# Order of the last norm's deviation, the token product, a gate, a mean and one GpSimd addition in a four-stage transformer block

## The diff under test

GpSimd: the sum for D's norm goes ahead of low part 0, and the addition x + x1 (`b_xx`) goes from behind the recurrence's difference (`a_d2`, after low part 15) to ahead of low part 8. ScalarE: `rstd3` goes ahead of second-layer Gelu tiles 4 and 5. VectorE: the last step of the recurrence's output is cut off and done behind gate 0 of the next block. TensorE: D's mean goes ahead of k0, the variance product in h3 stands after 12 products instead of 16, and the next chunk's token product stands behind y3 instead of y5.

```diff
--- before.py
+++ after.py
@@ -648,11 +648,11 @@
                             eng.tensor_tensor(st[:, i % RING], st[:, i % RING], pieces[i][1], ALU.subtract).then_inc(w_lo, 1)
                 if A:
                     a_sum(*a)
-                lows(n, 0, 1)
-                if B:
-                    b_sum(*b)
                 if D:
                     d_sum(*d)
+                lows(n, 0, 1)
+                if B:
+                    b_sum(*b)
                 lows(n, 1, 2)
                 if B:
                     b_sum_sq(*b)
@@ -669,11 +669,11 @@
                 lows(n, 6, 8)
                 if A and more(n):
                     g_modes(n + 1, 1)
+                if B:
+                    b_xx(*b)
                 lows(n, 8, 16)
                 if A:
                     a_d2(*a)
-                if B:
-                    b_xx(*b)
                 lows(n, 16, 18)
                 if B:
                     b_sum3(*b)
@@ -929,14 +929,10 @@
                         c_gelu(n - 2, 2, m)
                 if B:
                     b_sq3(*b)
-                if Cc:
-                    for m in range(4, 6):
-                        c_gelu(n - 2, 2, m)
-                if B:
                     b_rstd3(*b)
                 if Cc:
                     tables(GELU)
-                    for m in range(6, 8):
+                    for m in range(4, 8):
                         c_gelu(n - 2, 2, m)
 
             straight(stages)
@@ -1251,6 +1247,8 @@
                 after(eng, a_act, "thy1", n)
                 after(eng, a_vec, "n1", n)
                 eng.scalar_tensor_tensor(cur(e1[:, 1]), cur(e1[:, 1]), 1.0, cur(e2[:, 1]), ALU.add, ALU.mult).then_inc(*a_vec.step("n2"))
+
+            def wkv_val(n, p):
                 after(eng, a_vec, "n2", n)
                 eng.scalar_tensor_tensor(cur(e1[:, 1]), cur(e1[:, 1]), 0.5, cur(vw[:]), ALU.mult, ALU.add).then_inc(*a_vec.step("y"))
 
@@ -1393,6 +1391,7 @@
                 first, second = (isinstance(n, int) and n == i for i in range(2))
                 gates(0)
                 if B:
+                    wkv_val(*b)
                     wkv_res(*b)
                 if isinstance(n, int) and n == CH:
 
@@ -1709,7 +1708,7 @@
                 for q, (o, w, x, c) in enumerate(todo[:-1]):
                     if i == 0 and q < 2 * FT and q % 2 == 0:
                         after(eng, c_pool, f"l{8 + c}", n)
-                    if q == 2 * FT and between:
+                    if q == 12 and between:
                         between()
                     mm(o, w, x, q == 0, False, skip_group_check=True)
                 if lows:
@@ -1749,11 +1748,12 @@
                         for step in steps:
                             {"w": c_w, "k": c_k, "h": c_h, "y": c_y}[step[0]](n - 2, int(step[1]), lows)
 
-                ffn("w0", "w1", "w2", "k0")
-                if B:
-                    b_mean(*b)
+                ffn("w0", "w1", "w2")
                 if D:
                     d_mean(*d)
+                ffn("k0")
+                if B:
+                    b_mean(*b)
                 ffn("w3", "k1", "w4")
                 if B:
                     b_var(*b)
@@ -1802,11 +1802,11 @@
                     c_h(n - 2, 3, lows, (lambda: b_var3(*b)) if B else None)
                 elif B:
                     b_var3(*b)
-                ffn("y3", "y4", "y5")
+                ffn("y3")
                 if A and more(n):
                     a_tok(n + 1, 0)
                     a_tok(n + 1, 1)
-                ffn("y6", "y7")
+                ffn("y4", "y5", "y6", "y7")
 
             a_tok(0, 0)
             a_tok(0, 1)
```

More of the change, by code:

```diff
@@ L650, in stages @@
                     a_sum(*a)
+                if D:
+                    d_sum(*d)
                 lows(n, 0, 1)
@@ L653, in stages @@
                     b_sum(*b)
-                if D:
-                    d_sum(*d)
                 lows(n, 1, 2)
@@ L1750, in ffn @@
                             {"w": c_w, "k": c_k, "h": c_h, "y": c_y}[step[0]](n - 2, int(step[1]), lows)
-                ffn("w0", "w1", "w2", "k0")
+                ffn("w0", "w1", "w2")
+                if D:
+                    d_mean(*d)
+                ffn("k0")
                 if B:
                     b_mean(*b)
-                if D:
-                    d_mean(*d)
                 ffn("w3", "k1", "w4")
```

## What the kernel has to compute

```python
h = tok(x)                               # state-space kernel: 2 Re(sum over 64 modes of C B dA^l)
# attn(h): RWKV time mix and channel mix
k, v, r = split(LN(h) @ W_tm)            # each mixed with the previous position
y = wkv(w, u, k, v)                      # recurrence over positions, log-sum-exp
x1 = h + sigmoid(r) * y
xn = LN(x1)
x2 = x1 + sigmoid(mix(xn)) * (square(relu(mix(xn @ W_cm))) @ W_cp)
h = LN(h + x2)
# ffn(h)
g = silu(h @ W_1 * s1) * (h @ W_2 * s2)
g = gelu(g @ W_h1 * sh1)
g = gelu(g @ W_h2 * sh2)
h = LN(h + g @ W_3 * s3)
```

## Baseline

| what | before |
|---|---|
| time, median of 3 | 2433.27 us (2432.51 to 2434.87) |
| the profiled execution's own time | 2436.08 us |
| its span in the profile | 2434.3 us |
| TensorE busy | 2273.8 us (93%) |
| VectorE busy | 1728.6 us (71%) |
| ScalarE busy | 1457.3 us (60%) |
| GpSimd busy | 1058.8 us (43%) |
| granted TensorE clock, mean | 0.96 |
| chain that ended last | PE 63%, VectorE 18%, issue 10%, GpSimd 6%, ScalarE 3% |
| ScalarE table loads (L692) | 295, 1283 ns each, 378.5 us |
| Ln and Exp of the deviation (L743, L745) | 0.48 and 0.42 us |

### Its profile

One profiled execution on the slowest core, in us unless ns is written; L12 is line 12 of the kernel. 1 busy time (PEld: TensorE's weight loads), 2 busy tenths in 40 slices (PEclk: granted clock), 3 DMA queues, 4 the chain that ended last, 5 costly groups with the idle time before them and its releaser, 6 DMA issues.

```text
span 2434.3 us, 41488 instructions
## 1 busy us (share of the span) xinstructions
PE 2273.8 (93%) x15268; PEld 2110.6 (87%) x15268; DVE 1728.6 (71%) x3259; ACT 1457.3 (60%) x2705; POOL 1058.8 (43%) x1298
## 2 busy tenths in 40 slices
PE   8358999999999999999999999999999999999997
PEld 4348999899999998999998999999989999999887
DVE  4777777777777777777777777777777777777631
ACT  7334655665666566666655665666566666655644
POOL 1223444444454444445444444454454445444433
PEclk9568999999999999999999999999999999999998
DMA  8012111110111111111111110111111011111100
GB/s 241 26 41 75 34 41 46 48 46 24 48 39 39 43 48 48 30 41 42 39 41 47 48 43 28 48 39 39 44 48 48 29 42 40 37 44 40 40 22 10
DMA packets 145119, 110.39 MB, mean 45 GB/s; under 512 B 59920, under 2 KB 137872, under 8 KB 144912
## 3 DMA queue, kind: packets, MB, share of 16 engines
q1 hardware_dynamic: 141744, 96.13, 13.6%
q10 hardware_dynamic: 3168, 11.54, 1.5%
HBM read 95.05 MB, written 12.58 MB: 44 GB/s over the span
## 4 chain that ended last, share of the span: by engine, by line
PE 63%; DVE 18%; issue 10%; POOL 6%; ACT 3%; DMA 0%; POOLq 0%; DVEq 0%; ACTq 0%
PE wide L1503 33%; PE bank L1503 30%; DVE e L1213 4%; POOL ha L619 4%; DVE kk L1297 3%; DVE kk L1300 3%; DVE mw L1210 2%; DVE e L1229 1%; DVE Vt L1162 1%; DVE t L1225 1%; DVE V L1158 1%; POOL t L571 1%; ACT e L778 1%; ACT gt L852 1%; ACT e L780 1%
## 5 line engine op out<-in xcount | busy, mean ns | idle before, releaser
L619 POOL TENSOR_TENSOR ha<-gt,ha 128x256 fp32r<-128x256 f32 x512 | 434.6, 857 | 801.9 <-ACT gt L852 456.5
L1503 PE MATMUL wide<-ha,W_h 128*128 128x256 f32 x4096 | 546.5, 286 | 7.6 <-POOL ha L619 7.4
L1503 PE MATMUL wide<-hb,W_h 128*128 128x256 f32 x4096 | 546.8, 289 | 2.8 <-POOL hb L619 2.8
L1503 PEld LDWEIGHTS wide<-hb,W_h 128*128 128x128 f32 x4096 | 514.8, 190 | 12.1 <-POOL hb L619 3.7
L1503 PEld LDWEIGHTS wide<-ha,W_h 128*128 128x128 f32 x4096 | 508.8, 188 | 18.1 <-POOL ha L619 13.3
L692 ACT ACT_TABLE_LOAD x295 | 378.5, 1283 | 5.2
L1503 PE MATMUL bank<-hx,W 128*128 128x256 f32 x2048 | 324.1, 308 | 16.4 <-DVE hx L1327 9.8
L1503 PEld LDWEIGHTS bank<-hx,W 128*128 128x128 f32 x2048 | 291.1, 208 | 27.4 <-DVE hx L1327 10.0
L852 ACT ACTIVATE gt<-wide,prm 128x256 f32<-128x256 f32 x512 | 255.9, 500 | 26.8 <-POOL ha L619 26.7
L1503 PE MATMUL bank<-kk,wcs 128*128 128x256 f32 x1024 | 248.6, 386 | 11.1 <-DVE kk L1300 7.4
L1503 PE MATMUL bank<-xn,wcs 128*128 128x256 f32 x1024 | 243.1, 380 | 0.0
(11 more groups left out here) (233 smaller groups left out, 3243.3 us busy)
## 6 DMA issues: line engine op xcount, KB each, us to landing
wcs<-w_cs SPq DMA_DIRECT2D x256, 256.0 KB, 3.4
st<-h ACTq DMA_DIRECT2D x16, 512.0 KB, 4.3
cin<-c_in SPq DMA_DIRECT2D x64, 128.0 KB, 2.7
out<-hres SPq DMA_DIRECT2D x32, 256.0 KB, 3.5
tpq<-tg_later SPq DMA_DIRECT2D x4, 896.0 KB, 4.3
pq<-tpq SPq DMA_DIRECT2D x64, 52.0 KB, 2.4
st<-w ACTq DMA_DIRECT2D x6, 512.0 KB, 6.0
pq<-tpq SPq DMA_DIRECT2D x64, 32.0 KB, 2.3
```

What stands on the lines that cost most here:

```text
L619: eng.tensor_tensor(split_to(u, 1), gt[:, u % 2], split_to(u, 0), ALU.subtract).then_inc(*c_pool.step(f"l{u}"))
L1503: return eng.matmul(out_, w, x, start=start, stop=stop, **kws)
```

## On the chip

The kernel now needs 1.6% less time.

| | before | changed |
|---|---|---|
| time, median of 4 | 2433.46 us (2432.51 to 2434.87) | 2394.66 us (2393.44 to 2397.13) |
| span in the profile | 2434.3 us | 2392.0 us |
| TensorE busy | 2273.8 us | 2270.8 us |
| granted TensorE clock, mean | 0.960 | 0.975 |
| time of one steady block | 70.08 to 70.49, mean 70.26 us | 68.96 us, give or take 0.05 |

The changed kernel is 38.8 us faster, 1.6%: ratio 0.9841, 95% interval 0.9824 to 0.9858. The time of one block is the distance in the timeline from one block's residual of the feed-forward (`c_res`) on VectorE to the next. TensorE's busy time hardly moved; what went is the rest of the span, 160.5 us before and 121.2 us after.

The account below looks back on a forecast made before the run. TensorE was taken to bound the steady block (2273.8 of 2434.3 us), with its idle time to be won. Terms: 0.9 + 0.25 - 0.35 = 0.8 us a block, 24 us over 30 blocks: 2409 us, range 2392 to 2429.

Parts of the forecast that it names:

- The end of the block: W_3 products' wait for GpSimd's low parts, shortened by doing the deviation before Gelu tiles 4 and 5: gain 0.9 us a block.
- the token product fills the wait for tile 4: At the block's end on TensorE: the token product covers the wait for Gelu tile 4, within the 0.9 us a block.
- a delay of x1: x1 comes 0.7 us later, so the mean may wait: a loss of 0.15 us a block.
- VectorE's differences: VectorE's two differences, 3.09 us beside GpSimd's addition, come over 1 us earlier without it: gain 0.25 us a block.
- the scaling that the addition meets: The moved addition meets the first norm's scaling ahead of the W_tm products: a loss of perhaps 0.2 us a block.
- The slower way: Addition holds VectorE's scaling 1.49 us, W_tm products start 0.8 us late, end gains nothing: about 2445 us; slower, chance 0.08.

## Afterwards

### Why the prediction was right in its total and wrong in its parts

The forecast was 24 us faster, 2409 us, in a range of 2392 to 2429 us; measured were 38.8 us, 2394.7 us, just inside the range's fast end. That it lies inside is partly luck: the sum left out about half of the gain, and a gain that it counted did not come. The cause of the gain is TensorE's idle time at both ends of a block, in two parts of nearly equal size. The end of the block alone (the deviation, the variance and the token product moved) made the kernel before 23.4 us faster. Setting the rest beside it, without the addition of x and x1, brought another 19.5 us (2411.0 to 2391.6 us); that is the start of the block, with the last step of the recurrence's output behind gate 0 (VectorE's first product of the feed-forward) and D's sum and mean moved ahead. Putting this start back in the changed kernel cost 23.4 us. The addition took back about 3 us there, and 7.1 us where it was the only difference between two kernels with the old start (2411.0 and 2418.1 us). By block: 70.26 us before, 69.43 with the end, 68.70 with the start, 68.96 with the addition.

- **The end of the block.** Forecast were 0.9 us a block from shorter waits for the low parts; 0.83 us came. The mechanism was right: W_3's waits for low parts went from 45.9 to 15.2 us. But 0.25 us of the 0.83 were not the waits themselves: the granted clock had fallen to half behind them. With the waits filled by useless products and nothing else moved, the clock no longer fell in the steady blocks and the kernel before was 6.6 us faster, 0.25 us a block. It was said that the token product fills the wait for tile 4. That was the condition for the whole part: with the token product alone put back, the changed kernel took 2475.5 us, about 40 us more than the kernel before. TensorE waited 1.29 us for tile 4's low part in the block that was read, and in 12 blocks the clock fell for nearly 7 us.
- **The start of the block** is the step that failed. The prediction took the moved step of the output only as a delay of x1, a loss of 0.15 us. The mean for B does wait a little more now (11.0 to 13.9 us over the run, 0.1 us a block). But that step stood ahead of gate 0 on VectorE. Two steps of TensorE hang on gate 0: w2 waits until it has read its bank, and k0 for the low part made of its result. In the kernel with only the end changed they waited 0.51 and 0.32 us in every block. Moving the step, with D's sum and mean, gained 0.73 us a block (69.43 to 68.70). With that step alone put back, the changed kernel took 2430.9 us. The wait was hard to see beforehand: in the block that was read the clock was down and w2 came late by itself, and over the run w2's waits for gate 0 summed to only 6.0 us. With the clock kept up the wait stood in all 30 blocks, 15.3 us.
- **VectorE's differences.** They were forecast to gain 0.25 us a block, less 0.2 us for the scaling that the addition meets. They came 1 us faster (3.09 to 2.03 us), but with the addition put back the changed kernel took 2391.6 us, 3.1 us less, with blocks shorter by 0.26 us. So the charge was right and the gain was not. The gain was counted from the 11.1 us that TensorE stood idle ahead of the products of VectorE's square (L1300 before). Of these, 7.4 us were waits for the square: two in the whole run, the longest 3.7 us, both ahead of the first steady block, and so no wait of each block.
- **The slower way** did not come: it had the addition hold the norm's scaling by its whole 1.49 us, the W_tm products start 0.8 us late and the end gain nothing. The scaling was held up by 0.87 us, TensorE waited 0.20 us for it, and the end gained.

What the moves at the start are worth each by itself was not separated. The output's last step put back alone costs 36 us, more than the whole start, as D's sum then runs beside it and it takes 1.11 us instead of 0.69; the W_tm products' wait for the norm's scaling also grew, by 12.3 us over the run, for a reason that stays open. D's sum and mean were not tried alone.

### What to carry to other kernels

Read a wait's count and its longest beside its sum: a sum over the run that is two long waits ahead of the first steady block says nothing of a steady block. When an operation is moved off an engine's list, look at what stood right behind it there, not only at who reads its result. A reordering that makes one engine's results later can still win if independent work is moved into the new gap; without that it can lose, as moving the deviation did when the token product stayed behind y5 (2475.5 us, and 2435.9 without the change).

### What the hardware showed

- Waits of 0.99 and 0.40 us at a block's end went ahead of TensorE's granted clock falling from 1.00 to 0.50, in two blocks of three. With 0.17 and 0.21 us in their place it did not fall, nor when the longer waits were filled with products of no use, nor behind the single wait of 0.93 us for gate 0. In the kernel before the falls cost 6.6 us beside the waits themselves, though at half clock TensorE's next products came so late that they hid part of the wait for gate 0 (6.0 us in place of 15.3).
- VectorE operations on fp32 tiles stretched beside GpSimd's: the output's last step from 0.69 to 1.11 us beside a 1.12 us sum, the two differences to 3.09 us beside 2.8 us of GpSimd's work and to 2.03 us beside 1.31 us of it, where two of the same operation and shape took 0.88 us elsewhere, the scaling with a single tile as input from 0.74 to 1.61 us beside the 1.76 us addition. The Trainium skill says, in "SBUF — State Buffer", section "Who interferes with whom", that a VectorE instruction with two SBUF inputs contends with a GpSimd instruction that reads SBUF. The trace agrees, by the output's last step, which reads two tiles. The same section of the Trainium skill says that `tensor_scalar` can contend as well, in modes that use the port pair shared with GpSimd, when its operands allow them. The scaling's longer time fits that; the trace does not show the mode.
